# The opening of a state-space stage: moments split four and two, two powers on GpSimd, broadcasts to four bank pairs, evictions shared with VectorE

### What does this kernel compute?

```python
xn = layernorm(x)
# branch 1: a second layernorm, a diagonal recurrence over time with 64 states per channel, a projection
xm = layernorm(xn) * ln_gamma + ln_beta
dt = exp(log_dt); dA = exp(-exp(log_A) * dt[:, None]); dB = B_param * dt[:, None]
h[t] = dA * h[t-1] + dB * xm[t][:, None]
y[t] = einsum('dn,dn->d', C_param, h[t]) + D_param * xm[t]
branch1 = xn + y @ W_out.T + b_out
# branch 2: two linear layers, weights made ternary by their mean absolute value
branch2 = gelu(xn @ ternary(W1).T + b1) @ ternary(W2).T + b2
out = x + branch1 + branch2
```

### Which lines change?

- The six moments are made in two groups: 0 to 3 into pQ, 4 and 5 into pY. mrg waits for the first group alone. The columns of all six are made later, into pW, after both groups have been copied to SBUF.
- Powers 4 and 5 are made by GpSimd; VectorE does the statistics of chunks 0 and 1 straight after power 3.
- The four broadcasts of moment rows go to pY, pW, pX and pQ; VectorE evicts the two in pX and pQ, ScalarE the others.
- VectorE makes u of chunk 0 before the columns go into Va and mst. TensorE does the local product of chunk 0 in two halves, with the transposes of V between them.
- The load of B and C moves from SyncE's queue to ScalarE's, sel8 goes to the head of GpSimd's, and the loads of x for chunks 2 and 3 wait until the two tables (cQ, PF) are in.

```diff
@@ -39,7 +39,9 @@
 STREAM_USE = {p: sum(1 for q in STREAM_SLOT if q < p and STREAM_SLOT[q] == STREAM_SLOT[p])
               for p in STREAM_SLOT}
 NMR = 2 * NKX
-CW = (NKX + 1) * NMR
+KM = 32 + 2 * (NKX - NU)
+CM = 2 * NU * NU + 2 * (NKX - NU) ** 2
+CW = CM + NMR
 RWID = 3 * 512 + 3 * 128
 K_ORDER = [0, 1, NU] + list(range(2, NU))
 BC_ORDER = [NU] + list(range(NU))
...
@@ -96,8 +106,9 @@
     cC = np.zeros((128, CW))
     for hf in range(2):
         for k in range(NKX):
-            cC[64 * hf:64 * hf + 64, k * NMR + 2 * k + hf] = 1.0
-    cC[0:NMR, NKX * NMR:] = np.eye(NMR)
+            lo, row = _moment_cols(k).start, 2 * (k % NU) + hf
+            cC[64 * hf:64 * hf + 64, lo + row] = 1.0
+            cC[row + (32 if k >= NU else 0), CM + 2 * k + hf] = 1.0
     cS = np.zeros((2 * NU, 2 * NU * 128))
     for r in range(2 * NU):
         cS[r, r * 128:(r + 1) * 128] = 1.0
...
@@ -430,9 +444,10 @@
             def _(sy):
                 sy.dma_start(rows[0:2, :], rows_in.ap()).then_inc(d_rows, 16)
                 sy.dma_start(lA[:, :], abc_in.ap()[:, 0:512]).then_inc(d_lA, 16)
-                sy.dma_start(lBC[:, :], abc_in.ap()[:, 512:1536]).then_inc(d_abc, 16)
                 sy.wait_ge(d_lA, 16)
                 for c in range(4):
+                    if c == 2:
+                        sy.wait_ge(d_tab, 32)
                     sy.dma_start(gx[c][:, :],
                                  x_in.ap()[c * 128:(c + 1) * 128, :]).then_inc(d_x[c], 16)
 
@@ -567,18 +582,25 @@
 
             @blk.gpsimd
             def _(gp):
+                gp.dma_start(sel8[0:2 * NU, :], cS_in.ap()).then_inc(d_sel, 16)
+                gp.memset(mrow[0:32, :], 0.0).then_inc(s_mz, 1)
                 gp.memset(wv[0][:, :], 0.0)
                 gp.memset(wv[1][:, :], 0.0)
                 gp.memset(Va[0][:, :], 0.0)
                 gp.memset(Va[1][:, :], 0.0).then_inc(s_zero, 1)
                 gp.dma_start(cID[:, :], cID_in.ap()).then_inc(d_cid, 16)
                 gp.dma_start(cID16[:, :], cID_in.ap()).then_inc(d_cid, 16)
-                gp.dma_start(sel8[0:2 * NU, :], cS_in.ap()).then_inc(d_sel, 16)
                 gp.dma_start(cQ[:, :], cQ_in.ap()).then_inc(d_tab, 16)
                 gp.dma_start(PF[:, :], cP_in.ap()).then_inc(d_tab, 16)
                 gp.wait_ge(s_zero, 1)
                 gp.dma_start(wv[0][0:NV, :], cWE_in.ap()).then_inc(d_we, 16)
                 gp.dma_start(wv[1][RW:RW + NV, :], cWE_in.ap()).then_inc(d_we, 16)
+                for k in range(NU, NKX):
+                    if k == NU:
+                        gp.wait_ge(s_w, NU)
+                    gp.tensor_tensor(wk[k][:, :], wk[k - 1][:, :], lG[:, :],
+                                     ALU.mult).then_inc(s_wp, 1)
+                    gp.drain()
                 gp.wait_ge(d_x[1], 16)
                 for q in range(4):
                     gp.dma_start(woT[:, q * 2048:(q + 1) * 2048],
@@ -637,9 +659,10 @@
 
             @blk.scalar
             def _(ac):
+                ac.dma_start(lBC[:, :], abc_in.ap()[:, 512:1536]).then_inc(d_abc, 16)
+                ac.dma_start(cC[:, :], cC_in.ap()).then_inc(d_cC, 16)
                 ac.dma_start(gh[0:2 * NU, :], bass.AP(rows_in, 512, [[0, NU], [RWID, 2], [1, 512]])
                              ).then_inc(d_gh, 16)
-                ac.dma_start(cC[:, :], cC_in.ap()).then_inc(d_cC, 16)
                 ac.dma_start(par[:, :], par_in.ap()).then_inc(d_par, 16)
                 ac.wait_ge(s_cst, 1)
                 ac.activation(dump[:, 0:1], cst[:, 0:1], AF.Exp)
@@ -725,20 +748,23 @@
                                   bias=0.0, scale=1.0).then_inc(s_yWev, 1)
 
                 gm_evict(0)
+                sqrt1(0)
+                ac.wait_ge(s_mrow, 1)
                 ac.wait_ge(s_mrg, 1)
-                ac.activation(mrow[0:NMR, :], pQ[0:NMR, 512:1024], AF.Copy, bias=0.0,
+                ac.wait_ge(s_mz, 1)
+                ac.activation(mrow[0:2 * NU, :], pQ[0:2 * NU, 512:1024], AF.Copy, bias=0.0,
                               scale=1.0).then_inc(s_mev, 1)
                 gm_evict(1)
-                sqrt1(0)
+                normalise(0)
                 gm_evict(2)
-                normalise(0)
-                gm_evict(3)
-                gm_evict(4)
                 sqrt2(0)
                 normalise(1)
+                ac.wait_ge(s_mrow, 2)
+                ac.activation(mrow[32:KM, :], pY[0:KM - 32, 0:512], AF.Copy, bias=0.0,
+                              scale=1.0).then_inc(s_mev, 1)
                 xT_evict(0)
+                xT_evict(1)
                 VT_evict(0)
-                xT_evict(1)
                 yT_evict(0)
                 VT_evict(1)
                 sqrt1(1)
@@ -935,17 +961,19 @@
                 dv.drain()
                 power(3)
                 stats(0)
-                dv.drain()
-                power(4)
                 stats(1)
                 dv.drain()
-                power(5)
                 aggregate(0)
                 dv.wait_ge(s_mrow, 1)
                 dv.wait_ge(d_gh, 16)
                 dv.tensor_tensor(mrg[0:2 * NU, :], pQ[0:2 * NU, 512:1024], gh[0:2 * NU, :],
                                  ALU.mult).then_inc(s_mrg, 1)
                 finish_pair(0)
+                dv.wait_ge(s_bc, 4)
+                dv.tensor_copy(gm[2][:, :], pX[:, :]).then_inc(s_gmd, 1)
+                dv.wait_ge(s_bc, 5)
+                dv.tensor_copy(gm[3][:, :], pQ[:, :]).then_inc(s_gmd, 1)
+                dv.drain()
 
                 v3 = [Va[i].ap().rearrange("p (b r) -> p b r", r=RW) for i in range(2)]
                 m3 = mst.ap().rearrange("p (b r) -> p b r", r=NR)
@@ -957,7 +985,7 @@
                     if c >= 2:
                         dv.wait_ge(s_ssm, c - 1)
                     for k in K_ORDER:
-                        if c == 0:
+                        if c == 0 and k not in (2, 3):
                             dv.wait_ge(s_gm, BC_ORDER.index(k) + 1)
                         dv.tensor_tensor(u[c % 2][k][:, :], xn[c % 4][:, :], gm[k][:, :], ALU.mult)
                     if c == 0:
@@ -980,7 +1008,8 @@
                     dv.tensor_tensor(v3[c % 2][:, :, 0:NR], S3[:, :, :], m3[:, :, :],
                                      ALU.mult).then_inc(s_vm, 1)
 
-                mom = pQ[:, 0:8 * NKX].rearrange("p (k b) -> p k b", b=8)
+                make_u(0)
+                mom = pW[:, 0:8 * NKX].rearrange("p (k b) -> p k b", b=8)
                 dv.wait_ge(s_mom, 1)
                 dv.wait_ge(d_par, 16)
                 dv.wait_ge(s_zero, 1)
@@ -998,7 +1027,6 @@
                         mom[:, k, :].unsqueeze(2).to_broadcast([128, 8, k + 1]),
                         gam8.unsqueeze(2).to_broadcast([128, 8, k + 1]), ALU.mult)
                 inst.then_inc(s_vm, 1)
-                make_u(0)
                 make_u(1)
                 make_V(1)
                 stats(2)
@@ -1290,12 +1318,15 @@
                     if c >= 1:
                         te.wait_ge(s_yTev, c)
                     for hb in range(2):
-                        for k in K_ORDER:
-                            for b in range(4 * hb, 4 * hb + 4):
-                                bs = slice(b * 128, (b + 1) * 128)
-                                te.matmul(pY[:, bs], u[c % 2][k][:, bs],
-                                          PP[c % 2][:, k * 128:(k + 1) * 128],
-                                          start=(k == 0 and b == 4 * hb), stop=False)
+                        ssm_local_half(c, hb)
+
+                def ssm_local_half(c, hb):
+                    for k in K_ORDER:
+                        for b in range(4 * hb, 4 * hb + 4):
+                            bs = slice(b * 128, (b + 1) * 128)
+                            te.matmul(pY[:, bs], u[c % 2][k][:, bs],
+                                      PP[c % 2][:, k * 128:(k + 1) * 128],
+                                      start=(k == 0 and b == 4 * hb), stop=False)
 
                 def ssm_state(c):
                     te.wait_ge(s_vt, c + 1)
@@ -1334,22 +1365,27 @@
                 inst.then_inc(s_bc, 1)
 
                 def moment(k):
-                    te.wait_ge(s_w, k + 1)
-                    inst = te.matmul(pQ[0:NMR, 512:1024], cC[:, k * NMR:(k + 1) * NMR],
-                                     wk[k][:, :], start=(k == 0), stop=(k == NKX - 1))
-                    if k == NKX - 1:
+                    if k < NU:
+                        te.wait_ge(s_w, k + 1)
+                    else:
+                        te.wait_ge(s_wp, k - NU + 1)
+                    dst = (pQ[0:2 * NU, 512:1024] if k < NU else pY[0:KM - 32, 0:512])
+                    inst = te.matmul(dst, cC[:, _moment_cols(k)], wk[k][:, :],
+                                     start=(k in (0, NU)), stop=(k in (NU - 1, NKX - 1)))
+                    if k in (NU - 1, NKX - 1):
                         inst.then_inc(s_mrow, 1)
 
                 def moment_columns():
-                    te.wait_ge(s_mev, 1)
```

(45 more changed lines are left out.)

### What does the profiler show before the change?

How to read it: one execution, slowest core, us unless ns; L and a number is a source line. 1 busy time by engine, 2 the same in 40 slices (tenths; PEclk the granted TensorE clock), 3 DMA queues, 4 the chain that set the end, 5 groups by cost and what they waited for, 6 DMA issues and landing times.

```text
span 556.9 us, 9419 instructions; the slowest of 8 cores (553.7 to 556.9 us)
## 1 busy us (share of the span) xinstructions
PE 533.3 (96%) x3228; PEld 269.0 (48%) x3228; DVE 392.7 (71%) x579; ACT 293.6 (53%) x357; POOL 108.8 (20%) x115
## 2 busy tenths in 40 slices
PE   5788999999999999999999998999999999999997
PEld 1466777677444444444344443444444444444443
DVE  6788888875699965669996997976747373553833
ACT  3668899998535888877777767322110202011000
POOL 7000000000100097778760000001101101010000
PEclk9699999999999999999999999999999999999999
DMA  7999999959889998722224974039584647354411
GB/s 194 201 266 307 316 296 297 306 174 318 279 253 327 348 343 287 230 77 83 91 89 154 275 230 138 1 86 215 163 213 81 165 110 167 119 118 152 76 77 75
DMA packets 21918, 107.17 MB, mean 192 GB/s; under 512 B 3014, under 2 KB 3014, under 8 KB 14576
## 3 DMA queue, kind: packets, MB, share of 16 engines
q1 hardware_dynamic: 15844, 86.79, 50.2%
q0 software_dynamic: 5728, 19.69, 15.7%
q10 hardware_dynamic: 300, 0.09, 0.1%
HBM read 92.19 MB, written 16.78 MB: 196 GB/s over the span
## 4 chain that ended last, share of the span: by engine, by line
PE 77%; DVE 7%; DVEq 5%; ACT 4%; issue 3%; DMA 3%; SPq 0%; ACTq 0%
PE pX L1483 10%; PE pY L1483 10%; PE pW L1320 8%; PE pQ L1483 7%; PE pW L1483 7%; PE pY L1296 6%; PE pW L1420 4%; PE pX L1420 4%; PE pY L1420 3%; PE pY L1434 3%; PE pQ L1420 3%; PE pX L1434 3%; PE pQ L1434 2%; PE pW L1434 2%; DMA p<-w 2%
## 5 line engine op out<-in xcount | busy, mean ns | idle before, releaser
L632 POOL DMA_DIRECT2D xr<-scr_yw x16 | 13.7, 854 | 210.6 <-ACT xr L852 210.6
L1320 PE MATMUL pW<-woT,yT 128*128 128x512 bf16 x240 | 54.2, 379 | 0.4 <-ACT yws L724 0.4
L962 DVE TENSOR_TENSOR u<-xn,gm 128x1024 bf16<-128x1024 f16 x80 | 49.5, 685 | 0.4 <-issue 0.2
L852 ACT ACTIVATE xr<-xr,sb,sa 128x1024 f32<-128x1024 f32 x16 | 19.9, 1244 | 47.3 <-DMA xr<-x 47.2
L1296 PE MATMUL pY<-PP,u 128*128 128x128 bf16 x640 | 39.5, 222 | 0.7 <-ACT yT L717 0.7
L1296 PEld LDWEIGHTS pY<-PP,u 128*128 128x128 bf16 x640 | 37.2, 100 | 1.1 <-issue 0.8
L1320 PEld LDWEIGHTS pW<-woT,yT 128*128 128x128 bf16 x240 | 22.7, 98 | 25.5 <-issue 0.5
L589 POOL DMA_DIRECT2D scr_yw<-yws x16 | 8.5, 532 | 126.8 <-ACT yws L724 126.8
L846 ACT ACTIVATE fold<-pW 128x512 f32<-128x512 f32 x4 | 2.4, 599 | 53.9 <-PE pW L1483 53.9
L1420 PE MATMUL pW<-xT,w1q 128*128 128x512 f16 x128 | 29.1, 379 | 1.1 <-ACT h L785 1.1
L1420 PE MATMUL pQ<-xT,w1q 128*128 128x512 f16 x128 | 28.9, 379 | 0.6 <-DVE w1q L1044 0.6
(11 more groups left out here) (219 smaller groups left out, 1117.4 us busy)
## 6 DMA issues: line engine op xcount, KB each, us to landing
p<-w SPq DMA_DIRECT2D x16, 1024.0 KB, 5.7
g<-w SPq DMA_DIRECT2D x15, 1024.0 KB, 9.1
kr<-w SPq DMA_DIRECT2D x14, 1024.0 KB, 13.2
gx<-x SPq DMA_DIRECT2D x16, 512.0 KB, 7.8
scr_yw<-yws POOLq DMA_DIRECT2D x16, 512.0 KB, 9.2
xr<-x SPq DMA_DIRECT2D x16, 512.0 KB, 4.7
xr<-scr_yw POOLq DMA_DIRECT2D x16, 512.0 KB, 6.2
out<-xr SPq DMA_DIRECT2D x15, 512.0 KB, 3.3
```

Source lines behind the costliest of these rows:

```text
L632: gp.dma_start(xr[i][:, :], scr_yw.ap()[e * 128:(e + 1) * 128, :], accum_op=ALU.add).then_inc(d_acc[i], 16)
L852: ac.activation(xr[i][:, :], xr[i][:, :], AF.Identity, bias=sb[:, e:e + 1], scale=sa[:, e:e + 1]).then_inc(s_xs, 1)
L962: dv.tensor_tensor(u[c % 2][k][:, :], xn[c % 4][:, :], gm[k][:, :], ALU.mult)
L1320: inst = te.matmul(pO[i][:, hf * 512:(hf + 1) * 512], yT[i % 2][:, b * 128:(b + 1) * 128], woT[:, q:q + 512], start=(b == 0), stop=(b == 7))
```

### How long did it take before?

| what | value |
|---|---|
| time, median of 3 runs | 562.86 us (558.85 to 614.45) |
| the profiled execution's own time | 558.43 us |
| span of its slowest core | 556.9 us (all cores 553.7 to 556.9) |
| busy, share of the span | TensorE 96%, VectorE 71%, ScalarE 53%, GpSimd 20% |
| chain that ended last, by engine | TensorE 77%, VectorE 7%, VectorE's queue 5%, ScalarE 4%, DMA 3% |

### Faster or slower?

New time over old: 1.0086, so slower.

The change makes the kernel slower: the ratio of after to before is 1.0086, 95% interval 1.0057 to 1.0115. After took 563.70 to 567.76 us, median 566.91. The median of all executions of before beside it was 572.26 us, since it holds some with disturbed cores; the ratio leaves those out. The profiled execution of after took 566.36 us (558.43 before) and its slowest core spans 564.8 us (556.9).

The account below looks back on a forecast made before the run. VectorE's program order bounds the opening, nearly full TensorE the rest from about 50 us. Starting mrg 2.3 us earlier, less 1.4 us of moved column work, nets about 1 us: 559.0 us, 8 times in 10 between 555.5 and 563.0.

Parts of the forecast that it names:

- an even trade: VectorE's opening: two evictions taken on for two powers given away, called nearly even; net gain about 1 us, or 0.2%.
- the opening is handed on to the end: From about 50 us TensorE is busy 26.23 of 27.00 us, so the opening's gain reaches the end nearly whole.
- The sum for VectorE: Opening: mrg about 2.3 us earlier, mrg to u about 5 us again, columns 1.4 us later; net gain about 1 us.
- From power 1 to mrg: VectorE's opening: powers 4, 5 and their moments leave the stretch before mrg, which begins near 15.0, about 2.3 us earlier.
- the first four moments in PSUM by then: Ahead of mrg: the first four moments should be in PSUM before mrg begins near 15.0 us.
- From mrg to the first u: VectorE: mrg, broadcasts and two evictions of 1.1 to 1.3 us, about 5 us again; u begins near 20.0.
- The moved work on the columns: VectorE: the columns' work goes behind u of chunk 0 and is not removed, about 1.4 us.
- statistics of chunk 2: Opening of the next chunk pair on VectorE: begins near 29.6 us, from 30.51 - 2.3 + 1.4.
- The way to the other side: Opening loads: B and C delay A, x of chunks 2 and 3 lands late; loop 2 to 3 us later, about 563 us.

### Why was the prediction wrong?

**The main cause.** The prediction forecast 559.0 us, a gain of about 1 us, and a range up to 563.0; after took 563.70 to 567.76. The kernel became 0.86% slower because W_out, the weights of the first projection, was loaded later. Its load stands behind the two new powers in GpSimd's program. The two take 2.5 us, and the drain behind each holds the engine on: 2.7 to 4.9 us behind the first, 0.65 behind the second. So W_out was issued at 18.2 to 21.5 us and not at 11.7 to 13.5, and the first projection, which begins at about 38 us, could begin its second half only at 41.7 to 44.8 us. With a semaphore in place of the drains alone W_out was issued 2.3 us later than before instead of 6.7 (medians of the cores), and the kernel took 1.0042 times the time of before (1.0020 to 1.0064). With W_out issued ahead of the powers as well it took 1.0005 times (0.9982 to 1.0028). With nothing but one drain put into the kernel before it took 1.0095 times (1.0064 to 1.0127). The first two remove the loss, the third makes it out of nothing.

**The step that failed: what stands behind the work on the engine that takes it.** The prediction followed VectorE, which gives two powers away, and did not ask what GpSimd does next. It counted two evictions against two powers as an even trade, and put the powers on GpSimd at nothing without a row of that engine. Their arithmetic is 1.27 us each; their drains cost more. On every core the second power begins 0.4 to 1.0 us after the last of GpSimd's own earlier loads has landed. On the slowest core of after the landing times of the two tiles loaded last are (the view of one tile, first wv, the weights of the state, then the table PF):

```profile
DMA to landing us min/median/max: 8.0/8.7/9.4
```

```profile
DMA to landing us min/median/max: 9.6/9.6/9.6
```

Issued at 9.28, 9.79 and 8.75 us the last of them lands between 18.7 and 19.2; power 5 begins at 19.61. On core 0 of the same execution the state weights take 5.4 to 6.0 us, so they are in by 15.8, and power 5 begins there at 16.25:

```profile
9.83 0.55 POOL L597 DMA_DIRECT2D wv<-cWE  x1
...
16.25 1.26 POOL L601 TENSOR_TENSOR wk<-wk,lG 128x512 f32<-128x512 f32 x1 [2.76 <-issue]
18.16 2.22 POOL L606 DMA_DIRECT2D woT<-wo  x4 [0.65 <-issue]
```

The instruction rows do not show this wait: the row of the load of PF is 0.59 us long and the load takes 9.6. The Trainium skill, "Perfetto Trace Analysis", section "DMA Instruction — SWDGE (GPSIMD)", says that such a row ends when the last descriptor is written and not when the data have moved; the two numbers agree with that. That a drain waits for the landing stands on the eight cores here, on the run with the semaphore, where the gap of 2.7 to 4.9 us between the powers is gone (2.68 us for both), and on the kernel before with one drain, where W_out is issued 0.9 to 1.5 us after that last landing on every core.

**W_out had little slack.** The trace of before could have told it. Its four loads were issued from 12.96 to 14.5 us and took up to 23.7 us:

```profile
DMA to landing us min/median/max: 11.0/16.2/23.7
```

In the chain of after the longest landing is that of the last load (23.17 + 21.52 us). If that holds before too, the last landed at 38.2 on this core. The first projection began at 38.32, and its second half, which reads the last two loads, at about 40.1 (half of 3.62 us later). By the same reckoning the slack was 1.9 to 5.0 us on the eight cores, about 4 at the median. The issue came 6.7 us later, so about 2.7 were left to wait; measured were 0.4 to 4.1 us, median 2.8, on every core. On five of the eight cores TensorE then ran all or part of the second half at the lower of its two clock levels, 1.2 and not 2.4 GHz: on the slowest core eight matmuls took 3.34 us at a granted clock of 0.56 (44.8 to 48.2 us; it was 0.63 from 38 to 42 us, ahead of the wait), against 1.89 us on a core where the clock was 1.00. Why it was low on some cores and not on others no run shows.

TensorE being full from then on, the prediction's point that the opening is handed on to the end held, and it worked for the loss: the first linear product began 4.0 us later (median of the cores) and 4.7 on the latest, and 0.86% of 560 us are 4.8. The two profiled executions lie farther apart, 564.8 against 556.9 us. Of these 7.9 us, 5.2 stand at the first linear product of their slowest cores; the other 2.7 come after it, where the cores of after took 406.7 to 411.7 us and those of before 407.2 to 409.0. What made them stays open: with W_out first and the loads as before, at 1.0004 times the time of before, one core took 411.4 there.

**The sum for VectorE** was right in its mechanism and too large by 0.6 us. It is judged on the kernel with W_out first and the loads as before. From power 1 to mrg its eight cores took 4.96 to 6.44 us, median 5.37, where 5.3 was forecast. The prediction had the first four moments in PSUM by then; on five of the eight cores mrg still waited for them, 0.27 to 1.45 us. From mrg to the first u were 4.97 us (median), as forecast (an eviction measured 1.22 us, 1.1 to 1.3 was the estimate). The moved work on the columns cost 0.95 us, where 1.4 was forecast. But power 1 itself began 0.74 us later than before, which the sum had at zero. So statistics of chunk 2 began 0.3 us earlier and not 0.9, and the time was that of before within 0.2%. On its core where power 1 began as early as on the core that the sum was read from, mrg began at 14.84 and the statistics at 28.96, even earlier than forecast:

```profile
9.74 2.26 DVE L943 TENSOR_TENSOR wk<-wk,lG 128x512 f32<-128x512 f32 x3
...
14.84 0.68 DVE L968 TENSOR_TENSOR mrg<-pQ,gh 8x512 bf16<-8x512 f32 x1
19.80 3.10 DVE L989 TENSOR_TENSOR u<-xn,gm 128x1024 bf16<-128x1024 f16 x5 [0.23 <-issue]
...
28.96 0.69 DVE L907 BATCH_NORM_STATS2 bns<-gx 128x6 f32<-128x512 f32 x1
```

Part of why power 1 stays late stands in the rows. VectorE casts a small tile (selb) ahead of its first product with A, from which the powers are made. Before, on the slowest core, with the last of GpSimd's memsets at the head:

```profile
3.61 1.13 DVE L923 CAST selb<-rows 2x256 bf16<-2x256 f32 x1
5.16 0.52 POOL L573 MEMSET Va<- 128x512 bf16 x1
```

and on the core of the rows above:

```profile
3.79 3.58 DVE L948 CAST selb<-rows 2x256 bf16<-2x256 f32 x1
6.68 0.55 POOL L589 MEMSET Va<- 128x512 bf16 x1
7.30 0.67 DVE L950 TENSOR_TENSOR lA_s<-lA_s,dte 128x512 f32<-128x512 f32 x1
```

The change puts a load and a memset ahead of the other memsets, so these end at 7.2 us and not at 5.7. On all eight cores of this kernel the cast ends at 7.36 to 7.38 us (before 4.73 to 5.20), and the product with A begins at 7.3, though the exponentials that it needs were done at 5.9 to 7.2. On four cores B and C then came 0.56 to 0.73 us later still. That the memsets stretch the cast is read from these rows; no run moved them alone.

The powers on GpSimd were not free for VectorE either. One of its operations on 128x2 elements took 0.16 us on every core of the two kernels without them. With W_out first and the loads as before it took 0.26 to 1.30 us on the seven cores where a power ran on for over 0.2 us after it began. On one core two such operations took 1.30 and 1.25 us, and the first u came 6.08 us behind mrg and not 4.97:

```profile
15.49 2.72 POOL L606 TENSOR_TENSOR wk<-wk,lG 128x512 f32<-128x512 f32 x2
15.54 1.30 DVE L926 TENSOR_TENSOR vt<-mv,rstd 128x2 f32<-128x2 f32 x1
16.98 1.25 DVE L932 TENSOR_TENSOR y<-vt,rstd 128x2 f32<-128x2 f32 x1
```

**The way to the other side** that the prediction named was half right. It ran: the load of B and C beside that of A, the table that the powers start from, delays A, x of chunks 2 and 3 lands late, the loop begins 2 to 3 us later, and the time is about 563 us. A was delayed: its exponential begins 1.4 us later (6.50 against 5.06, median of the cores), and 5.34 with B and C back behind it on the same queue. The Trainium skill, "Trainium Kernel Development and Optimization", section "Key Constraints", says that loads from all three queues run on the same 16 DMA engines and interleave; A, slowed by a load that another queue issued, agrees. But this did not cost the time: the statistics of chunk 2 began 0.1 us later than before, and with A still late and W_out first the kernel took 1.0005 times the time of before. And x of chunk 3 did land after VectorE wanted it, 3.3 us on the slowest core, in the run with a semaphore for the drains, where W_out was issued before it; in after itself W_out was issued later still, and no core waited for x of chunk 3. That the time came near 563 us is not this path's doing.

Not tried: the held loads of x alone, the memsets at the head as before, and the drains with nothing of GpSimd's outstanding.

### What carries over to other kernels?

Before work is moved to an engine that "has time", read its program from there on: what it issues next waits for the moved work and for every fence that comes with it. Here a load issued late was paid 20 us on, where it is used. Work out the slack of each transfer as issue plus its longest landing against its first reader; where the delay would be larger, put the issue ahead of the arithmetic. Order two dependent instructions on GpSimd by a semaphore of their own where loads of the same engine are on their way.

### What did the runs show of the hardware?

A drain on GpSimd waited until the engine's own loads had landed: 2.7 to 4.9 us between two instructions in after, and 10 to 11.7 us ahead of W_out in the kernel before with one drain, where without it the cores waited 2.1 to 3.9 us there for x. With its own loads landed the same drain cost at most the 0.65 us between power 5 and W_out. VectorE issues no loads here, and its drains show no such hold: on the slowest core of after, with x of chunk 1 on its way from SyncE's queue until 15.6 us, the drains between the powers left three of them in 2.26 us, as before.

While GpSimd ran a power of 1.27 us with two inputs, an operation of VectorE with two inputs of 128x2 elements took up to 1.30 us and not 0.16.
